# Query norms on VectorE by Newton steps, y centred from its bank, x transposed ahead of the output projection, one power for x and y, the position network spread over the steps

### What is the reference?

```python
x = x + L0(x)    # attention, bias table of 16 heads, causal and key masks
x = x + L1(x)    # attention with unit-length q and k, bias from a small position network
x = x + L2(x)    # mixture of 8 experts, 2 per token, and one shared expert
x = x + L3(x)    # attention like L0, other weights

def layernorm(x, g):
    return (x - mean(x)) * rsqrt(var(x) + 1e-5) * g

# L0 and L3: 16 heads of 64, one k and one v for all heads, one extra "null" key and value
xn = layernorm(x, g_in)
q = heads(xn @ Wq) / 8;  k, v = split(xn @ Wkv)
sim = q @ concat(nk, k).T + concat(null_bias, bias);  sim[masked] = -max
return layernorm(softmax(sim) @ concat(nv, v) @ Wo, g_out)

# L1: as above, but
q = l2norm(q) * q_scale;  k = l2norm(k) * k_scale      # t / max(norm(t), 1e-12), over the 64 of a head
sim = 8 * q @ k.T + rel_pos_bias                        # rel_pos_bias: three small matmuls with layernorm and silu
return layernorm(softmax(sim) @ v @ Wout, g_out)
```

### What was edited?

- **Query norms.** POOL's query_norms and its semaphore are gone. After the second qs item of a pair DVE computes the reciprocal roots of all 32 sums in a partition itself: a shift and an integer multiply-add for a first value, then three Newton turns of three instructions.
- **y.** DVE's y_stats also subtracts the mean and multiplies by gout, out of y_ps into yc, and this frees the bank. POOL computes only variance plus EPS and the power, in one go with those of x where the step has a single x tile (norms; last_norm at the two ends). ACT scales yc in place by the power (scale_y), behind take_out, take_probs and the xT item; POOL then only adds to X (finish_y), now behind its two shifts.
- **Order.** On PE the xT item stands ahead of the output projection, the other items behind it as before. On ACT and DVE the xT item stands ahead of the exponentials and the sums; ACT's normalisation of x is now behind the items. On DVE keys() stands ahead of the sums, y_stats and x_stats behind both sums.
- **Position network.** pos_start(0) is at the end of DVE's step 0, its norm and silu in step 1, the pos items 0 and 1 in steps 1 and 2 in place of 0 and 1; the second layer's norm and silu are in step 3. router_constants is ahead of masks(0) on POOL.
- causal("L1") and null_logits("L1") on POOL wait for other semaphores, as the buffers have other last readers.

```diff
@@ -32,6 +32,7 @@
 TEMPERATURE = 8.0
+RSQRT_MAGIC = float(0x5F3759DF)
...
@@ -65,7 +66,7 @@
     plan = {PRO: [("xT", 0, 0), ("kv", 0, 0), ("q", 0, 0), ("kvt", 0, 0), ("q", 0, 1), ("q", 0, 2), ("q", 0, 3)],
-            0: [("xT", 1, 0), ("kv", 1, 0), ("q", 1, 0), ("kvt", 1, 0), ("q", 1, 1), ("q", 1, 2), ("pos", 0, 0)]}
+            0: [("xT", 1, 0), ("kv", 1, 0), ("q", 1, 0), ("kvt", 1, 0), ("q", 1, 1), ("q", 1, 2)]}
...
@@ -74,7 +75,8 @@
             plan[2 * m - 2] += [("qs", m, 0)]
-    plan[1] += [("pos", 1, 0)]
+    plan[1] += [("pos", 0, 0)]
+    plan[2] = [("pos", 1, 0)] + plan[2]
...
@@ -803,9 +813,10 @@
                     probs_transposed(s - 1)
+                items(s, "xT")
...
                     out_projection(s - 2)
-                items(s)
+                items(s, "projections")
...
@@ -1063,13 +1077,10 @@
-            def take_y(s):
+            def scale_y(s):
                 sa.wait_ge(y_normed, s + 1)
-                if s >= 2:
-                    sa.wait_ge(x_done, s - 1)
-                at = s % 2
-                nc.scalar.activation(yt[:, at, :], y_bank(s), ACT.Identity, bias=y_shift[:, at:at + 1], scale=y_rstd[:, at:at + 1]
-                                     ).then_inc(y_taken, 1)
+                sa.wait_ge(y_taken, s + 1)
+                nc.scalar.activation(yc[:, s % 2, :], yc[:, s % 2, :], ACT.Copy, scale=xy_rstd[:, s % 2, 1:2]).then_inc(y_scaled, 1)
...
@@ -1084,24 +1095,25 @@
             def step(s):
-                if due(s - 3, s):
-                    take_y(s - 3)
...
                     take_probs(s - 1)
+                items(s, "xT")
+                if due(s - 3, s):
+                    scale_y(s - 3)
...
                     exponential(s, k)
+                if s in (1, 3):
+                    pos_exponential(s // 2)
+                items(s, "projections")
                 for tile in x_tile_at(s):
-                    normalised_x(tile)
-                items(s)
+                    normalised_x(tile, s)
...
                     prepare("L1", "q", s - 2)
-                if s == 3:
-                    pos_exponential(1)
...
@@ -1318,21 +1329,41 @@
-            def y_norm(s):
-                at = s % 2
-                pool.wait_ge(y_stats_done, s + 1)
-                if s >= 2:
-                    pool.wait_ge(y_taken, s - 1)
-                linked(ts(y_var[:, at:at + 1], y_mv[:, at, 1:2], EPS, None, ALU.add))
-                linked(tt(y_rstd[:, at:at + 1], y_var[:, at:at + 1], minus_half[:, 0:1], ALU.pow))
-                ts(y_shift[:, at:at + 1], y_mv[:, at, 0:1], y_rstd[:, at:at + 1], -1.0, ALU.mult, ALU.mult).then_inc(y_normed, 1)
+            def norms(s, y):
+                ring, which = s % 2, slice(0 if alone(s) else 1, 2 if y is not None else 1)
+                if which.start == which.stop:
+                    return
+                tile = x_tile_at(s)[0] if alone(s) else None
+                if tile is not None:
+                    pool.wait_ge(x_stats_done, tile + 1)
+                    pool.wait_ge(xn_ready, tile - 1)
+                if y is not None:
+                    pool.wait_ge(y_stats_done, y + 1)
+                    if y >= 2:
+                        pool.wait_ge(y_scaled, y - 1)
+                linked(ts(xy_var[:, ring, which], xy_mv[:, ring, which, 1], EPS, None, ALU.add))
+                ins = tt(xy_rstd[:, ring, which], xy_var[:, ring, which], minus_half[:, which], ALU.pow)
+                if y is not None:
+                    ins.then_inc(y_normed, 1)
+                    if tile is not None:
+                        pool.wait_ge(y_normed, y + 1)
+                else:
+                    linked(ins)
+                if tile is not None:
+                    ts(xy_shift[:, ring:ring + 1], xy_mv[:, ring, 0, 0:1], xy_rstd[:, ring, 0:1], -1.0, ALU.mult, ALU.mult
+                       ).then_inc(x_normed, 1)
+            def last_norm(y):
+                ring = y % 2
+                pool.wait_ge(y_stats_done, y + 1)
+                pool.wait_ge(y_scaled, y - 1)
+                linked(ts(xy_var[:, ring, 1:2], xy_mv[:, ring, 1:2, 1], EPS, None, ALU.add))
+                tt(xy_rstd[:, ring, 1:2], xy_var[:, ring, 1:2], minus_half[:, 0:1], ALU.pow).then_inc(y_normed, 1)
             def finish_y(s):
-                pool.wait_ge(y_taken, s + 1)
-                if s % NT == 0:
-                    pool.wait_ge(w_rest_landed[layer(s)], REST_LOADS)
-                linked(tt(yt[:, s % 2, :], yt[:, s % 2, :], W[layer(s)]["gout"], ALU.mult))
-                tt(x_of(s), x_of(s), yt[:, s % 2, :], ALU.add).then_inc(x_done, 1)
+                pool.wait_ge(y_scaled, s + 1)
+                tt(x_of(s), x_of(s), yc[:, s % 2, :], ALU.add).then_inc(x_done, 1)
...
@@ -1363,38 +1394,26 @@
-            def query_norms(m, n):
-                wait_freed("qs", m, n)
-                chunks = slice(n * NP // 2, (n + 1) * NP // 2)
-                half = minus_half[:, 0:2 * NP].rearrange("p (t k c) -> p t k c", t=2, k=2)
-                for t in range(2):
-                    last = tt(qr[:, m % 2, t, :, chunks], q_sum[:, m % 2, t, :, chunks], half[:, t], ALU.pow)
-                last.then_inc(qr_ready, 1)
...
             def step(s):
+                for k in range(2):
+                    shift(s, k)
...
                     finish_y(s - 3)
-                for k in range(2):
-                    shift(s, k)
...
                     null_logits("L1")
-                tiles = x_tile_at(s)
-                if tiles:
-                    x_norm(tiles)
...
                     normalise(s, k)
-                if due(s - 2, s):
-                    y_norm(s - 2)
+                norms(s, s - 2 if due(s - 2, s) else None)
+                if len(x_tile_at(s)) > 1:
+                    x_norm(x_tile_at(s))
...
                     masks(1)
-                if s == 1:
-                    pos_norm(1)
-                if s == 2:
-                    router_constants()
+                if s in (0, 2):
+                    pos_norm(s // 2)
...
@@ -1559,18 +1577,43 @@
                         ve.wait_ge(x_normed, tile - TPG + 1)
-                    ins = nc.vector.bn_stats(x_stat[:, at, :], x_of(tile))
+                    ins = nc.vector.bn_stats(xy_stat[:, 0, :] if single else x_stat[:, at, :], x_of(tile))
...
                     at = tile % TPG
-                    nc.vector.bn_aggr(x_mv[:, at, :], x_stat[:, at, :]).then_inc(x_stats_done, 1)
-            def y_stats(s):
-                ve.wait_ge(y_done, s + 1)
-                linked(nc.vector.bn_stats(y_stat[:, :], y_bank(s)))
-                if s >= 2:
-                    ve.wait_ge(y_normed, s - 1)
-                nc.vector.bn_aggr(y_mv[:, s % 2, :], y_stat[:, :]).then_inc(y_stats_done, 1)
+                    if single:
+                        ve.wait_ge(x_normed, tile - 1)
+                        if s >= 4 and due(s - 4, s):
+                            ve.wait_ge(y_normed, s - 3)
+                        nc.vector.bn_aggr(xy_mv[:, s % 2, 0, :], xy_stat[:, 0, :]).then_inc(x_stats_done, 1)
+                    else:
+                        nc.vector.bn_aggr(x_mv[:, at, :], x_stat[:, at, :]).then_inc(x_stats_done, 1)
+            def y_stats(y):
+                ring = y % 2
+                ve.wait_ge(y_done, y + 1)
+                if y % NT == 0:
+                    ve.wait_ge(w_rest_landed[layer(y)], REST_LOADS)
+                linked(nc.vector.bn_stats(xy_stat[:, 1, :], y_bank(y)))
+                if y >= 2:
+                    ve.wait_ge(y_normed, y - 1)
+                    ve.wait_ge(x_done, y - 1)
+                nc.vector.bn_aggr(xy_mv[:, ring, 1, :], xy_stat[:, 1, :]).then_inc(y_stats_done, 1)
+                ve.wait_ge(y_stats_done, y + 1)
+                stt(yc[:, ring, :], y_bank(y), xy_mv[:, ring, 1, 0:1], W[layer(y)]["gout"], ALU.subtract, ALU.mult
+                    ).then_inc(y_taken, 1)
+            def query_norms(m):
+                v, result = [part[:, m % 2].rearrange("p t k c -> p (t k c)") for part in (q_sum, qr)]
+                r, s = root_a[:, :], root_b[:, :]
+                linked(ts(r.bitcast(I32), v.bitcast(I32), 1, None, ALU.logical_shift_right))
+                linked(ts(s.bitcast(I32), r.bitcast(I32), -1.0, RSQRT_MAGIC, ALU.mult, ALU.add))
+                for turn in range(3):
+                    linked(tt(r, s, s, ALU.mult))
+                    linked(stt(r, r, -0.5, v, ALU.mult, ALU.mult))
+                    linked(stt(s if turn < 2 else result, r, 1.5, s, ALU.add, ALU.mult))
...
@@ -1605,6 +1648,9 @@
                     last.then_inc(free, 1)
+                    if n == 1:
+                        ve.wait_ge(free, freed(kind, m, n)[1])
+                        query_norms(m)
...
@@ -1656,26 +1701,27 @@
                     score_max(s, k)
-                if s == 0:
-                    pos_silu(0)
-                tiles = x_tile_at(s)
-                if tiles:
-                    x_stats(tiles)
```

(24 more changed lines are left out.)

83 lines of the change are left out of this document (44 added, 39 removed).

### Where does the old version spend its time?

How to read it: one execution, slowest core, us unless ns; L and a number is a source line. 1 busy time by engine, 2 the same in 40 slices (tenths; PEclk the granted TensorE clock), 3 DMA queues, 4 the chain that set the end, 5 groups by cost and what they waited for, 6 DMA issues and landing times.

```text
span 520.9 us, 9961 instructions; the slowest of 8 cores (507.4 to 520.9 us)
## 1 busy us (share of the span) xinstructions
PE 425.1 (82%) x3930; PEld 358.2 (69%) x3930; DVE 249.6 (48%) x541; ACT 212.7 (41%) x371; POOL 243.9 (47%) x357
## 2 busy tenths in 40 slices
PE   6706696989959887997797799999999578999864
PEld 5606685877857776886676568787789577887533
DVE  2343474666226437356546534666545444546410
ACT  4403454556342543353534333423434335555321
POOL 3522359496656557566787532000100423757533
PEclk9966799999967878698977899999999988999887
DMA  7581400025000020002000006000000000000000
GB/s 168 72 228 31 123 3 1 1 55 160 2 0 1 1 82 1 1 2 81 1 2 1 2 0 144 0 1 0 2 1 0 1 2 1 12 14 21 11 10 20
DMA packets 24966, 16.44 MB, mean 32 GB/s; under 512 B 11072, under 2 KB 24152, under 8 KB 24920
## 3 DMA queue, kind: packets, MB, share of 16 engines
q1 hardware_dynamic: 24920, 15.81, 12.1%
HBM read 14.75 MB, written 1.06 MB: 30 GB/s over the span
## 4 chain that ended last, share of the span: by engine, by line
issue 31%; POOL 27%; PE 24%; DVE 8%; ACT 4%; SPq 3%; DMA 3%; POOLq 0%; ACTq 0%; DVEq 0%
POOL ex L1341 6%; PE y_ps L797 5%; POOL qr L1371 5%; POOL pr L1349 4%; PE pj_ps L666 3%; PE pt_ps L666 3%; DMA wo_late<-in_L_cond_b 3%; POOL yt L1334 2%; PE pj_ps L688 2%; DVE den L1651 2%; PE pt_ps L865 1%; PE sc_ps L865 1%; POOL x_rstd L1313 1%; PE pt_ps L688 1%; POOL y_rstd L1327 1%
## 5 line engine op out<-in xcount | busy, mean ns | idle before, releaser
L1341 POOL TENSOR_TENSOR ex<-sc,mx 128x520 f32<-128x520 f32 x48 | 50.3, 1056 | 88.5 <-DVE mx L1646 88.3
L797 PE MATMUL y_ps<-wo_late,oT 128*128 128x256 f32 x240 | 62.9, 421 | 9.7 <-ACT oT L1063 9.7
L797 PEld LDWEIGHTS y_ps<-wo_late,oT 128*128 128x128 f32 x240 | 49.9, 213 | 19.2 <-ACT oT L1063 11.4
L1076 ACT ACTIVATE ex<-ex 128x520 f32<-128x520 f32 x48 | 30.6, 637 | 64.6 <-POOL ex L1341 64.6
L1349 POOL TENSOR_TENSOR pr<-ex,rc 128x512 f32<-128x512 f32 x48 | 49.5, 1042 | 15.6 <-DVE rc L1654 15.6
L1371 POOL TENSOR_TENSOR qr<-q_sum,minus_half 128x8 f32<-128x8 f32 x16 | 27.2, 1713 | 31.0 <-DVE q_sum L1606 30.9
L1651 DVE TENSOR_REDUCE den<-ex 128x8 f32<-128x520 f32 x48 | 32.6, 680 | 17.1 <-ACT ex L1076 17.0
L1646 DVE TENSOR_REDUCE mx<-sc 128x8 f32<-128x520 f32 x48 | 33.4, 695 | 1.6
L1644 DVE TENSOR_TENSOR sc<-sc_ps,bias_late 128x512 f32<-128x512 f32 x32 | 22.0, 688 | 24.5 <-PE sc_ps L745 23.9
L1084 ACT ACTIVATE prT<-pt_ps 128x512 f32<-128x512 f32 x48 | 26.1, 599 | 17.4 <-PE pt_ps L765 17.4
L745 PEld LDWEIGHTS sc_ps<-kU,qT 64*64 64x64 f32 x1024 | 29.5, 154 | 4.8 <-issue 4.6
(11 more groups left out here) (351 smaller groups left out, 1119.3 us busy)
## 6 DMA issues: line engine op xcount, KB each, us to landing
wq_landing<-in_L_cond_Wq SPq DMA_DIRECT2D x3, 1024.0 KB, 7.8
X<-in_x SPq DMA_DIRECT2D x4, 256.0 KB, 5.3
wo_early<-in_L_cond_Wo SPq DMA_DIRECT2D x1, 1024.0 KB, 9.2
w_up<-in_L_cond_w_up SPq DMA_DIRECT2D x2, 512.0 KB, 11.7
wo_late<-in_L_cond_Wout SPq DMA_DIRECT2D x1, 1024.0 KB, 8.3
wq_landing<-in_L_cond_w_gate SPq DMA_DIRECT2D x2, 512.0 KB, 9.3
wo_early<-in_L_cond_w_down SPq DMA_DIRECT2D x1, 1024.0 KB, 5.5
wo_late<-in_L_cond_Wo SPq DMA_DIRECT2D x1, 1024.0 KB, 6.8
```

Of the source, the lines that this page charges most:

```text
L797: last = nc.tensor.matmul(y_bank(s), oT[:, s % 2, n, :], w["wo"][:, n, :], start=(n == 0), stop=(n == NP - 1))
L1076: nc.scalar.activation(ex[:, k], ex[:, k], ACT.Exp).then_inc(exp_done, 1)
L1341: tt(ex[:, k], sc[:, k], mx[:, k].unsqueeze(2).to_broadcast([P, NP, S + 1]), ALU.subtract).then_inc(shifted, 1)
```

### How fast was the old version?

| | |
|---|---|
| median of 3 runs | 524.59 us (518.84 to 531.37) |
| the profiled execution's own time | 522.59 us |
| its span on the slowest core (core 0) | 520.9 us |
| spans of the eight cores | 507.4 to 520.9 us |
| mean granted clock of PE on core 0 | 0.891 of full speed |
| PE matmul busy | 425.1 us (82%) |
| DVE, ACT, POOL busy | 249.6 us (48%), 212.7 us (41%), 243.9 us (47%) |
| the longest single wait of PE | 20.0 us |

### What was predicted before the run?

TensorE, busy 82%, was bound by its waits and the slow clock behind them. 522.6 - 17 - 52 + 9 - 20 = 442.6; 0.4 for each of 23 steps gave 451.6, and 2.0 for the median 454 us; range 432 to 486.

### Did it help?

The edit saved 11.6% of the run time.

The changed kernel takes 461.15 us, the median of 4 runs (460.99 to 477.9), against 523.04 of the kernel before; the ratio is 0.8844, with a 95% interval from 0.8764 to 0.8924. It is taken from executions in which neither die lagged behind the other, so it is not quite the quotient of the two medians. 454 was forecast, with a range from 432 to 486. The profiled execution took 461.11 us.

A forecast was written before the change was run, and what follows sets the result against it.

The forecast's parts named there:

- PE's waits: Whole kernel: the 20.0 us wait gone, no wait for xT_low over 1 us, kT waits of about 2.
- The first 52 us: Start of the kernel: DVE no longer blocks on the position network's load, PE resumes at 26.8 us; -17.0 us.
- Newton's length: DVE, once a pair: 11 dependent instructions on 128x32 at a pitch of 0.22, 2.4 us; upper bound 9.1 us.
- its cover: Even L1 steps: Newton lets DVE begin the maxima 1.1 us later, yet PE's wait goes from 3.6 to 1.9.
- The second rival: Newton contends with POOL: 9.1 us in place of 2.4, kd late, an episode each pair; 480 us, chance 0.08.
- loop finds DVE as its bound: Loop: DVE, with centring and Newton added, becomes what PE waits for; half the gain lost, 476 us, chance 0.17.
- Steps 1 to 15: Loop until the probabilities of tile 15: 244.2 us becomes 192.4 (work 170.8, waits 21.6), -52, then +9 for the clock.
- the clock term: Steps 8, 10, 12, 14: gaps of 1.9 us and more can lower the clock, about 3 us each; +9.
- handoffs: Whole step sequence: 0.4 us added for each of 23 steps for handoffs that weren't followed.
- the sign of being wrong: A clock in steps 7 to 12 that stays near 0.82 with the gaps gone.
- L3 and the tail: Steps 16 to 23 lose 12.8 us of 87.1, the tail from 494.2 loses 7; together -20.
- Step 16 at about 340: Sign expected after the change: step 16 starts at about 340 us.

The follow-up runs named there:

- powers_pool: The changed kernel with the inverse roots of the query norms taken as powers on POOL again in place of DVE's Newton chain; 461.01 us (ratio 0.8838).
- zero_all: The changed kernel with ACT writing zeros for the normalised x, the transposed probabilities and the scaled attention output; 451.92 us.
- xT_alone: The kernel before with only x's transposes moved: ahead of the output projection (TensorE) and exponentials (ACT), behind the maxima (DVE); 509.85 us against 519.24.
- xT_behind: The changed kernel with x's transposes put back behind the output projection (TensorE), the exponentials (ACT) and the sums (DVE); 476.81 us (ratio 0.9164).

### Why was the prediction right, and where it wasn't?

The time lies in the range and 7 us above the forecast. Of its steps:

- **PE's waits: right.** PE is back at 26.76 us (26.8 forecast); the wait in step 1 is 2.1 (2.5), that for x_done in step 14 is 2.5 (2.3), kd's is 1.5 in all on core 6 and 5.7 on core 4 (three of 1.9).
- **The first 52 us: right for the wrong core.** On the slowest core step 1's scores start at 33.7 in place of 52.3. But 10.0 of the 20.0 us belonged to one core with a late load; the others started between 43.4 and 48.8.
- **Newton's length: right where POOL is idle, its cover: wrong.** The chain is 11 instructions from 132.74 to 135.17, 2.43 us (the two-input ones take 191 to 193 ns), and POOL has no instruction from 131 to 136:

```profile
132.74 0.18 DVE L1611 TENSOR_SCALAR root_a<-q_sum 128x32 int32<-128x32 int32 x1
...
134.98 0.19 DVE L1616 SCALAR_TENSOR_TENSOR qr<-root_a,root_b 128x32 f32<-128x32 f32 x1
```

  The prediction's reason, that POOL has no long instruction when the chain runs, holds for three of the four pairs. In the last one POOL works for the experts, on core 6:

```profile
226.16 2.35 POOL L1399 TENSOR_TENSOR down_low<-wo_early,down_high 128x1024 fp32r<-128x1024 f32 x1
...
226.72 1.84 DVE L1611 TENSOR_SCALAR root_a<-q_sum 128x32 int32<-128x32 int32 x1
```

  DVE's first instruction takes 1.84 us in place of 0.18 and ends 0.05 us behind POOL's, and the chain takes 4.1 us. So it is on six of the eight cores (3.3 to 4.1 us). The second rival's price of 9.1 us at every pair didn't come, because POOL was idle at three of them; that the two engines don't hinder each other isn't shown, rather the opposite.

  That the swap is a gain falls with powers_pool: on a free core it costs 443.6 - 436.1 = 7.5 us. The rival "loop finds DVE as its bound" was the true mechanism there, at a third of its price.
- **Steps 1 to 15: the clock term failed.** Forecast: 244.2 - 52 + 9 and some 6 of handoffs, 207. The free core 4 takes 203.2 (34.2 to 237.4), the slowest core 220.5 (33.65 to 254.16). The term of +9 for short falls was meant to be the whole clock. It measured about that on core 4: a mean clock of 0.96 over the 203.2 us is (1 - 0.96) x 203.2 = 8 us. On core 6 the clock was 0.81 and 0.77, what the text named as the sign of being wrong, not by short falls but by a level that the rows of before don't show. It adds 17 us to that core and 9 to the time. The page of the Trainium skill cited above describes this level for all-core kernels, and the working didn't weigh it.
- **One row misread.** From 470 to 489 us PE's longest gap isn't 1.2 us but 1.9, the one that ends at 488.89. The window was cut at its end, and behind it the clock does fall, to 0.64 in the next two us and 0.51 in the two after:

```profile
488.89 5.41 PE L797 MATMUL y_ps<-wo_late,oT 128*128 128x256 f32 x16 [1.92 <-ACT oT L1063]
...
489.00:491.00 2.00, 2.00 (x6) 1.61 (x7) 0.00 (x0) 1.45 (x3) 2.00 (x3) 0.64 0.19 66
```

  The row still bears out gaps of up to 1.2 us at a clock of 1.00, but not that nothing falls in such a stretch.
- **L3 and the tail: right.** L3 takes 73.8 us (87.1 - 12.8 = 74.3 forecast), the tail 20.6 (26.7 - 7 = 19.7). The last projection still runs at half clock, 5.4 us.
- **"Step 16 at about 340"** didn't follow from the sum, which gives 407 - 17 - 52 + 9 + 6 = 353; it was 348.4 on core 4 and 365.0 on core 6. Elsewhere the sum slips by 0.2 us only (23 x 0.4 is 9.2, not 9.0).

Without 0.81, as zero_all shows, the kernel takes 452 and the sum was 2 us off. Part of that is luck: on core 4 the sum is 6 us too high (443.6 + 1.7 = 445.3 against 451.6), and the spread between free cores, which it doesn't have, makes up for it. With 0.81, the forecast was saved by its range. What stays open: what brings 0.81. Data is shown to matter (0 of 16 against 29 of 64), but isn't all. How full PE is isn't enough. The window of the experts on core 0 of the changed kernel, a core that left 0.81 forty us earlier, has PE full at 1.00:

```profile
254.20:365.00 110.80, 110.08 (x622) 88.70 (x621) 62.31 (x131) 40.34 (x73) 8.68 (x17) 1.00 0.08 18
```

and xT_alone met 0.81 with all its gaps; yet xT_behind never did in 16 pairs, where powers_pool on the same chip had 9 of 16.

### What carries over to other kernels?

Read a long first wait on every core, not on the slowest alone: a wait for a load can be one core's bad luck, and what a fix is worth is then not what that core shows (here 10.0 of the 20.0 us were that core's wait for its load, and the other 10.0 stood on the other cores too). When an engine is freed of work by giving it to another, look at who stands in the chain of the next dependent step; POOL's slow powers lay in idle time, and the fast Newton chain lay in front of the scores. And when PE's gaps close on all eight cores, price the loop once at 1.00 and once at 0.81: a core at 0.81 hides part of the small waits (the keys' place cost 5.9 us there and 14.6 on free cores, though nine Newton turns cost 14 on both), so an improvement can be real on free cores (7.5 us) and invisible in the time.

### What did the runs show of the hardware?

- A granted clock of 0.81, steady over about 161 us and then gone, on pairs of neighbouring cores (0/1, 2/3, 4/5, 6/7), starting at 54, at 90 to 101 or at 131 us in the profiled executions; 0 of 16 pairs with zeros in x, the probabilities and the attention output, and 0 of 16 in xT_behind with real data.
- A dependent chain of DVE instructions on 128x32 has a pitch of 0.22 us while POOL is idle. Beside POOL's product on 128x1024 (2.35 us) one of them took 1.84 us in place of 0.18, until POOL's had ended. The two 128x64 of keys() took 1.30 us in step 12 beside POOL's shift.
- DVE's wait for the same small load was between nothing and 10.0 us on the eight cores of one execution, and PE's wait behind it was 9.9 or 10.0 us longer on each of the seven that waited.
- A gap of 2.65 us on PE was followed by 7.2 us at a clock of 0.56; one of 1.33 us, in powers_pool at the same place, by none.
